# The second sort of a graph kernel's edges placed in two halves, its scatters begun in between, and 16 instead of 12 of their 28 pieces in the first stage

## The chip, the core and the metric

One core of one Trainium2 chip. The time is the device time of one launch in microseconds (us). Engines: PE (matmul), DVE (vector), ACT (scalar), POOL (GpSimd, which also issues the indirect DMAs), SP (issues plain DMAs).

## The reference, cut to what matters

```python
def reference(x, src, dst, ...):            # x [3125, 256], 50000 edges sorted by dst
    edge_index = jnp.stack([src, dst])
    x = x + _L0_gnn_ref(_layernorm(x), src, dst, ...)        # graph attention, sums over dst
    x = x + _L0_ffn_ref(_layernorm(x)[None], ...)[0]         # "slice" attention, no edges
    x = x + _L1_gnn_ref(_layernorm(x), edge_index, ...)      # messages over the edges, GRU
    x = x + _L1_ffn_ref(_layernorm(x)[None], ...)[0]         # 8 experts, top 2
    return x
# in _L1_gnn_ref the messages are summed by the other end of the edge, so that
# the kernel wants the same edges a second time, grouped by the node tile of src
```

## The kernel before

The work is cut into stages that follow each other: `setup`, `front`, `gat_edges`, `slice_attention`, `message_tables`, `message_edges`, `gated_update`, `experts`. Each is a block with one instruction stream per engine, and a barrier of all engines stands between two stages (`do`). So a stage lasts as long as its slowest stream, and what another stream has left over in it is lost.

Nodes lie in NT = 25 tiles of 128 rows, edges in a [128, EC = 392] array. `front` normalises the rows and multiplies them by the fused weights (PE `turn` and `project`, ACT `norm_row` and `keep_turned`, DVE `leave` for each tile), works out where each edge stands in the order by src, and computes a score of each edge (the "looks", DVE `hots`, `mark`, `pick` against PE `look`), then the running maxima (`scans`), and stores the edges' records (`rec_gat`), which `gat_edges` reads.

The second sort has three parts. DVE counts how many edges of each partition fall in each of the 25 buckets (`count(1)`). A matmul turns the counts into offsets (`off`). Then, for each bucket, four DVE instructions over all 392 columns mark its members, scan them with the offset as the start, multiply and add into `pos`. These four stand ahead of `leave(i)` of the same i. After the last bucket `pos` is cast to `pos_i`, and `positions_ready` lets POOL begin.

POOL then sends the edges (`send_edges`): 28 pieces of SEND = 14 columns. A piece is two small copies and 14 indirect scatters (L177) of 128 pairs of 8 bytes to the table `rec_src` in device memory. The pieces are dealt out to three stages by a line of constants: 12 to `front` (after `positions_ready`), 14 to `slice_attention`, 2 to `message_tables`. `message_edges` reads the table. Two buffers alternate, and a piece waits for the landing of the one two before it. At its end `send_edges` waits until all that it sent has landed. In `front`, `slice_attention` and `message_tables` the POOL stream has hardly anything else to do. In `gat_edges` and `message_edges` POOL gathers rows (L913, L1573).

Buckets are small integers in `bkt`; the scan, with `off` of the bucket as its start, gives each member the next free place.

Of the kernel before, what the change touches and what calls it, by code (L numbers as in the profile page):

```python
# [19 lines left out]
P = 128  # L20
N = 3125
NT = -(-N // P)
# [5 lines left out]
EC = 392  # L28
# [18 lines left out]
SEND = 14  # L47
# [6 lines left out]
BF = mybir.dt.bfloat16  # L54
assert LOOKS * LOOK == EC and LOOKS % 2 == 0 and PICKS * PICK == LOOK and PICK * NA * H1 <= 512

SENT_BY_SCORES, SENT_BY_SLICES, SENT_BY_MESSAGES = (0, 12), (12, 26), (26, EC // SEND)
assert EC % SEND == 0 and all(a % 2 == 0 == b % 2 for a, b in (SENT_BY_SCORES, SENT_BY_SLICES, SENT_BY_MESSAGES))
assert NT % U == 0 and EC % 28 == 0 and EREST < EC

# [98 lines left out]
        self.placed, self.scattering, self.sent = sem("send_placed"), sem("scattering"), [sem("sent0"), sem("sent1")]  # L159


def send_edges(pool, sender, table, first, last):

    nc, k, placed, sent = sender.k.nc, sender.k, sender.placed, sender.sent
    place, pair = sender.place, sender.pair
    with pool.Fori(0, (last - first) // 2) as g:
        for s in range(2):
            c = 2 * g + (first + s)

            pool.wait_ge(sent[s], 16 * SEND * g)  # L170
            nc.gpsimd.tensor_copy(place[:, s, :], k.pos_i[:, bass.ts(c, SEND)]).then_inc(placed, 1)
            nc.gpsimd.tensor_copy(pair[:, s, :, :].rearrange("p j c -> p (j c)"),
                                  k.edge_rec[:, bass.ts(c, 2 * SEND)]).then_inc(placed, 1)
            pool.wait_ge(placed, 4 * g + (2 * s + 2))
            pool.sem_inc(sender.scattering, 1)
            for j in range(SEND):
                nc.gpsimd.indirect_dma_start(  # L177
                    table[0:EP, :], bass.IndirectOffsetOnAxis(ap=place[:, s, j:j + 1], axis=0),
                    pair[:, s, j, :], None).then_inc(sent[s], 16)
    for s in range(2):  # L180
        pool.wait_ge(sent[s], 16 * SEND * (last - first) // 2)


def staggered(engine, stages):
# [221 lines left out]
def front(k):  # L406

    nc, t = k.nc, k.t
    ctx, sb, sem = phase(k)
    C = 2 * D + 2 * H1  # L410
    COLS, WIDE = LOOK * P, NA * H1
    SHARE = EC // 4
    with ctx:
        w_lin_t, w_gat = sb("w_lin_t", [P, KC, D]), sb("w_gat", [P, KC, D])
        b_col = sb("b_col", [P, KC])
# [8 lines left out]
        out = sb("out", [P, 4, D])  # L424

        bkt_i, bkt = sb("bucket_i", [P, EC], I32), sb("bucket", [P, EC])
        junk, scan, member, pos = (sb(n, [P, EC]) for n in ("junk", "scan", "member", "pos"))
        counts = sb("counts", [P, 2, NT])
        src_f = sb("src_f", [P, EC])
        small = sb("small", [P, 8])  # L430
        small_i = sb("small_i", [P, 8], I32)
        tot, off = sb("tot", [P, NT]), sb("off", [P, NT])
        grid, vrow = sb("grid", [NT, ST]), sb("vrow", [NT, P])
        starts = sb("starts", [P, ST])
        iota_q = sb("iota_q", [P, ST])
# [8 lines left out]
        low_f, high_f = sb("low_f", [P, EC]), sb("high_f", [P, EC])  # L444
        low_t = sb("low_t", [SHARE, 4, P], BF)
        near = sb("near", [P, LEVEL])
# [6 lines left out]
        sender = Sender(k, sb, sem)  # L453
# [10 lines left out]
        counted, ranked, sized, cum_ready, tiles_ready, grid_ready, table_ready = (  # L464
            sem(s) for s in ("counted", "ranked", "sized", "cum_ready", "tiles_ready", "grid_ready", "table_ready"))
# [3 lines left out]
        low_made, low_turned, low_kept, low_stored, positions_ready, parted, hot_made, looked, masked, picked = (  # L469
            sem(s) for s in ("low_made", "low_turned", "low_kept", "low_stored", "positions_ready", "parted",  # L470
                             "hot_made", "looked", "masked", "picked"))
        low_landed = [sem(f"low_landed{s}") for s in range(2)]

        with nc.Block() as block:
# [33 lines left out]
            @block.gpsimd  # L508
            def _(pool):
                nc.gpsimd.memset(k.el_er[:, NT * 2 * H1:], 0.0).then_inc(padded, 1)  # L510
                nc.gpsimd.memset(pos[:], 0.0).then_inc(padded, 1)
                nc.gpsimd.iota(iota_q[:], pattern=[[1, ST]], base=0, channel_multiplier=0,
                               allow_small_or_imprecise_dtypes=True).then_inc(numbered, 1)
                nc.gpsimd.iota(near[:], pattern=[[P, LEVEL]], base=0, channel_multiplier=1,
                               allow_small_or_imprecise_dtypes=True).then_inc(numbered, 1)
                pool.wait_ge(positions_ready, 1)
                send_edges(pool, sender, t["rec_src"], *SENT_BY_SCORES)

            @block.vector
            def _(dve):  # L520
                step = Steps(dve, dve_step)
# [4 lines left out]
                step(nc.vector.tensor_scalar(bkt_i[:], k.src_i[:], 7, None, ALU.arith_shift_right))  # L526
                step(nc.vector.tensor_copy(bkt[:], bkt_i[:]))

                def count(n):
                    for b in range(NT):  # L530
                        last = nc.vector.tensor_scalar(junk[:], bkt[:], float(b), 0.0, ALU.is_equal, ALU.add,
                                                       accum_out=counts[:, n, b:b + 1])
                        if b < NT - 1:
                            step(last)
                    last.then_inc(counted, 1)

                dve.wait_ge(k.x_loaded, 32)
                emit_norm(k, dve, st, mv, stats_ready, sqrt_ready, step)
                nc.vector.scalar_tensor_tensor(out=mv[:, 2, :], in0=mv[:, 0, :], scalar=-1.0, in1=mv[:, 4, :],
                                               op0=ALU.mult, op1=ALU.mult).then_inc(scaled, 1)  # L540
                count(1)

                step(nc.vector.tensor_copy(k.dst_f[:], k.dst_i[:]))
                step(nc.vector.tensor_copy(src_f[:], k.src_i[:]))
# [2 lines left out]
                step(nc.vector.tensor_copy(rec2[:, :, 1].bitcast(F32), src_f[:]))  # L547
                dve.wait_ge(ranked, 1)
                step(nc.vector.tensor_copy(tot[:], k.ps[:, 7, 0:NT]))
                step(nc.vector.tensor_tensor_scan(off[:], k.ones_e[:, 0:NT], tot[:], -1.0, ALU.mult, ALU.add))  # L550
                step(nc.vector.tensor_tensor(off[:], off[:], tot[:], ALU.subtract))
                step(nc.vector.tensor_tensor(off[:], off[:], k.ps[:, 7, 32:32 + NT], ALU.add))
                dve.wait_ge(w_ready, 1)
                dve.wait_ge(padded, 2)
                dve.wait_ge(numbered, 2)
# [1 line left out]
                def leave(i):  # L557
# [4 lines left out]
                    if i >= 4:  # L562
# [2 lines left out]
                    nc.vector.tensor_tensor(k.el_er[:, bass.ts(i, 2 * H1)], k.ps[:, bank + 1, 0:2 * H1],  # L565
                                            bias[:, D:], ALU.add).then_inc(added, 1)

                for i in range(NT):
                    step(nc.vector.tensor_scalar(member[:], bkt[:], float(i), None, ALU.is_equal))
                    step(nc.vector.tensor_tensor_scan(scan[:], k.ones_e[:], member[:], off[:, i:i + 1], ALU.mult, ALU.add))  # L570
                    step(nc.vector.tensor_tensor(member[:], member[:], scan[:], ALU.mult))
                    step(nc.vector.tensor_tensor(pos[:], pos[:], member[:], ALU.add))
                    leave(i)
                nc.vector.tensor_copy(k.pos_i[:], pos[:]).then_inc(positions_ready, 1)
                dve.wait_ge(added, NT)

                step(nc.vector.tensor_scalar(bkt_i[:], k.dst_i[:], 7, None, ALU.arith_shift_right))
                step(nc.vector.tensor_copy(bkt[:], bkt_i[:]))
                count(0)

                rec3 = rec[:].rearrange("p (j c) -> p j c", c=RW)
                nc.vector.tensor_copy(rec3[:, :, 0], k.src_i[:]).then_inc(rec_ready, 1)
# [99 lines left out]
                tail, head, first, final = (turned_ends[:, n, :] for n in range(4))  # L682
# [22 lines left out]
            def _(act):  # L705
                act.wait_ge(low_turned, 1)
                nc.scalar.copy(low_t[:], k.ps[0:SHARE, 7, :].rearrange("j (b p) -> j b p", p=P)).then_inc(low_kept, 1)
                emit_sqrt(k, act, mv, stats_ready, sqrt_ready)
# [32 lines left out]
            def _(pe):  # L741
                pe.wait_ge(low_made, 1)
                for b in range(4):
                    last = nc.tensor.transpose(k.ps[0:SHARE, 7, bass.ts(b, P)], low_f[:, b * SHARE:(b + 1) * SHARE], k.ident[:])
                last.then_inc(low_turned, 1)
# [1749 lines left out]
def graph(k, edges):  # L2495
# [18 lines left out]
    with nc.If(falls[0] != 0):  # L2514
        do(k, sort_pass, 0, P)
        do(k, sort_pass, 7, NT)
    do(k, front)
    do(k, gat_edges)

# [69 lines left out]
```

## Time and profile before

| | us |
|---|---|
| median of 3 runs | 2477.31 (2474.38 to 2480.9) |
| the profiled execution's own time | 2470.59 |
| its span, first to last instruction | 2468.9 |
| PE busy | 1822.0 (74%) |
| DVE busy | 1739.3 (70%) |
| POOL busy | 1428.8 (58%) |
| POOL, 392 scatters (L177) | 405.7, mean 1035 ns |
| mean granted TensorE clock | 0.855 of full speed |

The span is the sum of the stages; a share of busy time over all of it says little about one of them. Each has to be read by which stream ends last in it.

### The profile page before, as it was taken

What the parts mean: (1) busy time and instruction counts of PE and PEld (TensorE: products, weight loads), DVE (VectorE), ACT (ScalarE), POOL (GpSimd) and SP (SyncE); (2) the same over time, 40 slices, a digit from 0 to 9 for tenths busy, and PEclk for the clock granted to TensorE, in tenths of its full rate; (3) what the DMA queues carried; (4) which work ended last, traced back from release to release, by engine and by line L of the source; (5) the groups of instructions that cost most, each with busy time, mean ns of one, the idle gap of its engine ahead of it and who ended that gap; (6) DMA issues with size and microseconds to landing.
All of it is one profiled execution on the core that took longest, in us unless ns stands there. A gap on an engine that the chain in (4) does not pass through costs nothing. (4 is left out here: it accounts for less than half of the span.)

```text
span 2468.9 us, 50159 instructions
## 1 busy us (share of the span) xinstructions
PE 1822.0 (74%) x10697; PEld 1382.9 (56%) x10698; DVE 1739.3 (70%) x4095; ACT 556.9 (23%) x983; POOL 1428.8 (58%) x1496
## 2 busy tenths in 40 slices
PE   3939823888888883498727888888885999158993
PEld 2418722655555562265613666666663676158993
DVE  6988893777777777688335676777766566776664
ACT  1200000111111110122101333333331222116662
POOL 0057776777777772577763777777774110307881
PEclk8969965888888886599769999999998999568997
DMA  3102203444444442100001444334434000332225
GB/s 106 40 14 105 75 1 103 110 110 111 109 110 109 111 108 30 39 1 1 1 11 58 107 107 105 104 105 105 105 105 82 1 0 0 99 111 78 85 85 185
DMA packets 218842, 186.94 MB, mean 76 GB/s; under 512 B 152970, under 2 KB 182924, under 8 KB 218510
## 3 DMA queue, kind: packets, MB, share of 16 engines
q0 software_dynamic: 58624, 126.32, 18.4%
q1 hardware_dynamic: 157000, 56.55, 9.2%
q10 hardware_dynamic: 3142, 3.20, 0.4%
q8 instruction: 31, 0.51, 0.1%
q14 instruction: 45, 0.37, 0.1%
HBM read 160.22 MB, written 25.70 MB: 75 GB/s over the span
## 5 line engine op out<-in xcount | busy, mean ns | idle before, releaser
L1573 POOL DMA_INDIRECT p_rows<-tab_msg_rows,p_rec x416 | 397.6, 956 | 162.3 <-issue 125.8
L913 POOL DMA_INDIRECT p_rows<-tab_gat_rows,p_rec x416 | 409.3, 984 | 139.9 <-issue 125.2
L177 POOL DMA_INDIRECT tab_rec_src<-p_pair,p_place x392 | 405.7, 1035 | 137.8 <-issue 114.8
L1104 PE MATMUL banks<-p_msg,p_hot 128*128 128x264 f32 x832 | 315.9, 526 | 6.1 <-DVE p_acc L980 6.1
L1705 PE MATMUL banks<-large,p_hot_t 128*128 x832 | 210.1, 396 | 91.2 <-DVE p_msg L1613 82.1
L1624 DVE TENSOR_TENSOR large<-large,banks 128x257 f32 x416 | 173.8, 418 | 137.7 <-issue 114.3
L1705 PEld LDWEIGHTS banks<-large,p_hot_t 128*128 128x128 f32 x832 | 151.6, 192 | 148.8 <-issue 132.2
L1104 PEld LDWEIGHTS banks<-p_msg,p_hot 128*128 128x128 f32 x832 | 182.4, 248 | 93.1 <-DVE p_acc L980 59.1
L1715 PE MATMUL banks<-p_msg,p_hot 128*128 128x257 f32 x832 | 200.2, 383 | 4.1 <-DVE large L1624 4.1
L980 DVE TENSOR_TENSOR p_acc<-p_acc,banks 128x264 f32 x416 | 177.7, 427 | 32.3 <-issue 5.3
L1094 PEld LDWEIGHTS banks<-el_er,p_hot_t 128*128 128x128 f32 x832 | 107.4, 201 | 123.8 <-issue 123.4
L1046 ACT COPY p_hot_t<-banks 128x512 f32<-128x512 f32 x104 | 60.9, 585 | 470.3 <-PE banks L1083 239.9
L1094 PE MATMUL banks<-el_er,p_hot_t 128*128 x832 | 115.7, 266 | 67.9 <-issue 64.7
L1715 PEld LDWEIGHTS banks<-p_msg,p_hot 128*128 128x128 f32 x832 | 149.8, 191 | 23.8 <-ACT p_msg L1680 4.2
L1613 DVE TENSOR_TENSOR p_msg<-banks,p_rows 128x512 f32<-128x512 f32 x208 | 141.0, 687 | 19.5 <-DMA p_rows<-tab_msg_rows,p_rec 14.9
L836 PE MATMUL banks<-p_digits,p_hot_scans 128*128 128x104 bf16 x2352 | 121.2, 212 | 33.0 <-DVE p_el L646 17.6
L1680 ACT ACTIVATE p_msg<-p_msg 128x1024 f32<-128x1024 f32 x104 | 109.9, 1057 | 153.0 <-DVE p_msg L1613 151.7
L969 DVE TENSOR_TENSOR p_msg<-p_rows,p_msg 128x512 f32<-128x512 f32 x208 | 141.3, 684 | 3.5 <-DMA p_rows<-tab_gat_rows,p_rec 3.5
L836 PEld LDWEIGHTS banks<-p_digits,p_hot_scans 128*128 128x128 bf16 x2352 | 111.5, 99 | 43.8 <-DVE p_el L646 28.0
L2120 POOL DMA_INDIRECT p_rows<-tab_xn_rows,p_take x64 | 65.8, 1028 | 109.2 <-DVE p_take L2264 90.0
L937 DVE TENSOR_TENSOR p_hot<-iota,p_places 128x512 f32<-128x512 f32 x104 | 72.1, 694 | 77.4 <-issue 43.4
L1083 PE MATMUL banks<-ident,p_hot 128*128 128x128 f32 x416 | 70.3, 294 | 57.6 <-DVE p_hot L937 57.5
(467 smaller groups left out, 3864.3 us busy)
## 6 DMA issues: line engine op xcount, KB each, us to landing
p_low<-tab_low_rows SPq DMA_DIRECT2D x14, 896.0 KB
p_rec<-tab_rec_gat SPq DMA_DIRECT2D x416, 9.0 KB
p_rows<-tab_gat_rows,p_rec POOLq DMA_INDIRECT x416, 2.8
p_rec<-tab_rec_src SPq DMA_DIRECT2D x416, 1.0 KB
p_rows<-tab_msg_rows,p_rec POOLq DMA_INDIRECT x416, 2.7
tab_rec_src<-p_pair,p_place POOLq DMA_INDIRECT x392
p_w_l<-in_e_w SPq DMA_DIRECT2D x8, 512.0 KB, 8.8
p_w<-in_e_w SPq DMA_DIRECT2D x8, 512.0 KB
```

What stands on the lines that cost most here:

```text
L177: nc.gpsimd.indirect_dma_start(table[0:EP, :], bass.IndirectOffsetOnAxis(ap=place[:, s, j:j + 1], axis=0), pair[:, s, j, :], None).then_in ...
L836: last = nc.tensor.matmul(k.ps[:, g, bass.ts(n, WIDE)], hot[:, s, q, bass.ts(g * PICK + n, P)], digits[:, a, q, :], start=q == 0 and a == ...
L913: nc.gpsimd.indirect_dma_start(rows[:, s, :], None, t["gat_rows"][:, :], bass.IndirectOffsetOnAxis(ap=rec[:, s, 0:1], axis=0)).then_inc(ro ...
L969: nc.vector.tensor_tensor(msg[:, c, n:n + 2, 0:D].rearrange("p a (h d) -> p a h d", d=HD), rows[:, s:s + 2, :].rearrange("p a (h d) -> p a ...
L980: nc.vector.tensor_tensor(sums, sums, k.ps[:, 4 + n, 0:W], ALU.add).then_inc(added, 1)
L1094: last = nc.tensor.matmul(k.ps[:, 2 + c % 2, bass.ts(n, H1)], hot_t[:, c % 2, n, :], k.el_er[:, bass.ds(tile[n] * (2 * H1) + H1, H1)], sta ...
L1104: nc.tensor.matmul(k.ps[:, 4 + n, 0:W], hot[:, c * BATCH + n, :], msg[:, c, n, :], start=True, stop=True).then_inc(multiplied, 1)
L1573: nc.gpsimd.indirect_dma_start(rows[:, s, :], None, t["msg_rows"][:, :], bass.IndirectOffsetOnAxis(ap=rec[:, s, 0:1], axis=0)).then_inc(ro ...
L1613: last = nc.vector.tensor_tensor(msg[:, c % 2, 2 * h:2 * h + 2, 0:D], k.ps[:, 2 + h, :].rearrange("p (a b) -> p a b", b=D), rows[:, s0:s0 ...
L1624: nc.vector.tensor_tensor(sums, sums, k.ps[:, 4 + n, 0:W], ALU.add).then_inc(added, 1)
L1705: last = nc.tensor.matmul(k.ps[:, 2 + n // 2, bass.ts(n % 2, D)], hot_t[:, c % 2, n, :], k.source_part[:, bass.ds(tile[n] * D, D)], start= ...
L1715: nc.tensor.matmul(k.ps[:, 4 + n, 0:W], hot[:, c * BATCH + n, :], msg[:, c % 2, n, :], start=True, stop=True).then_inc(multiplied, 1)
```

## The change

It does four things. (1) The 28 pieces are dealt 16, 10, 2 instead of 12, 14, 2. (2) `count(1)` counts each half of the 392 columns by itself (50 instructions of 196 columns for 25 of 392), and one addition gives the whole. (3) The places of the first half of the columns are worked out for all 25 buckets first, then those of the second, whose offsets start where the first half's counts end. Two such half steps stand ahead of each `leave(i)`, so that the first half is finished ahead of `leave(12)`, and the second ahead of `leave(24)`. (4) `send_edges` is called twice in `front`: for the 14 pieces of the first half after the first `positions_ready`, and for 2 of the second half after the second. The first call still waits at its end for all that it sent.

```diff
-SENT_BY_SCORES, SENT_BY_SLICES, SENT_BY_MESSAGES = (0, 12), (12, 26), (26, EC // SEND)
+SENT_BY_SCORES, SENT_BY_SLICES, SENT_BY_MESSAGES = (0, 16), (16, 26), (26, EC // SEND)
...
-def send_edges(pool, sender, table, first, last):
+def send_edges(pool, sender, table, first, last, before=0):
...
-            pool.wait_ge(sent[s], 16 * SEND * g)
+            pool.wait_ge(sent[s], 16 * SEND * g + 8 * SEND * before)
...
     for s in range(2):
-        pool.wait_ge(sent[s], 16 * SEND * (last - first) // 2)
+        pool.wait_ge(sent[s], 8 * SEND * (last - first + before))
...
                 pool.wait_ge(positions_ready, 1)
-                send_edges(pool, sender, t["rec_src"], *SENT_BY_SCORES)
+                send_edges(pool, sender, t["rec_src"], SENT_BY_SCORES[0], HALF // SEND)
+                pool.wait_ge(positions_ready, 2)
+                send_edges(pool, sender, t["rec_src"], HALF // SEND, SENT_BY_SCORES[1], HALF // SEND - SENT_BY_SCORES[0])
...
-                count(1)
+                for n in range(2):
+                    count(part_counts[:, n, :], n * HALF, (n + 1) * HALF)
+                nc.vector.tensor_tensor(counts[:, 1, :], part_counts[:, 0, :], part_counts[:, 1, :], ALU.add).then_inc(counted, 1)
...
+                step(nc.vector.tensor_tensor(off[:, 1, :], off[:, 0, :], part_counts[:, 0, :], ALU.add))
...
+                def place(half, b):
+                    cols = slice(half * HALF, (half + 1) * HALF)
+                    step(nc.vector.tensor_scalar(member[:], bkt[:, cols], float(b), None, ALU.is_equal))
+                    step(nc.vector.tensor_tensor_scan(scan[:], k.ones_e[:, 0:HALF], member[:], off[:, half, b:b + 1],
+                                                      ALU.mult, ALU.add))
+                    step(nc.vector.tensor_tensor(member[:], member[:], scan[:], ALU.mult))
+                    step(nc.vector.tensor_tensor(pos[:, cols], pos[:, cols], member[:], ALU.add))
+                    if b == NT - 1:
+                        nc.vector.tensor_copy(k.pos_i[:, cols], pos[:, cols]).then_inc(positions_ready, 1)
+
                 for i in range(NT):
-                    step(nc.vector.tensor_scalar(member[:], bkt[:], float(i), None, ALU.is_equal))
-                    step(nc.vector.tensor_tensor_scan(scan[:], k.ones_e[:], member[:], off[:, i:i + 1], ALU.mult, ALU.add))
-                    step(nc.vector.tensor_tensor(member[:], member[:], scan[:], ALU.mult))
-                    step(nc.vector.tensor_tensor(pos[:], pos[:], member[:], ALU.add))
+                    for n in (2 * i, 2 * i + 1):
+                        place(n // NT, n % NT)
                     leave(i)
-                nc.vector.tensor_copy(k.pos_i[:], pos[:]).then_inc(positions_ready, 1)
```

On DVE, in the middle of `front`, the order before has for each tile one bucket of four instructions and the three of `leave`:

```order
L569 TENSOR_SCALAR p_member<-p_bucket 128x392
L570 SCALAR_TENSOR_TENSOR p_scan<-ones_e,p_off,p_member 128x392
L571 TENSOR_TENSOR p_member<-p_member,p_scan 128x392
L572 TENSOR_TENSOR p_pos<-p_pos,p_member 128x392
L560 TENSOR_TENSOR xs<-xs,banks 128x256
L564 TENSOR_TENSOR p_out<-banks,p_bias 128x256
L565 TENSOR_TENSOR el_er<-banks,p_bias 128x16
```

On DVE in the changed kernel, at the tile (the thirteenth) in which the first half is finished, the last half bucket of the first half, the cast that lets POOL begin, the first half bucket of the second half, and then `leave`:

```order
L575 TENSOR_SCALAR p_member<-p_bucket 128x196
L576 SCALAR_TENSOR_TENSOR p_scan<-ones_e,p_off,p_member 128x196
L578 TENSOR_TENSOR p_member<-p_member,p_scan 128x196
L579 TENSOR_TENSOR p_pos<-p_pos,p_member 128x196
L581 CAST pos_i<-p_pos 128x196
L575 TENSOR_SCALAR p_member<-p_bucket 128x196
L576 SCALAR_TENSOR_TENSOR p_scan<-ones_e,p_off,p_member 128x196
L578 TENSOR_TENSOR p_member<-p_member,p_scan 128x196
L579 TENSOR_TENSOR p_pos<-p_pos,p_member 128x196
L565 TENSOR_TENSOR xs<-xs,banks 128x256
L569 TENSOR_TENSOR p_out<-banks,p_bias 128x256
L570 TENSOR_TENSOR el_er<-banks,p_bias 128x16
```

Eight instructions of half the width stand where four stood, and the cast to `pos_i` has moved from behind the 25th tile to the 13th, with a second one in the 25th.

On POOL, at the end of `front`, the changed kernel has a second loop of two pieces (14 scatters each) behind the branch that closes the first; before, the stage's end (the branch and the barrier's ISA row) followed there:

```order
L166 COMPARE_AND_BRANCH
L166 UNCONDITIONAL_BRANCH
L171 COPY p_place<-pos_i 128x14
L172 COPY p_pair<-edge_rec 128x28
L177 DMA tab_rec_src<-p_pair,p_place 50176x2 x14
L171 COPY p_place<-pos_i 128x14
L172 COPY p_pair<-edge_rec 128x28
L177 DMA tab_rec_src<-p_pair,p_place 50176x2 x14
```

The first loop runs 7 times instead of 6, and the one in `slice_attention` 5 times instead of 7.

## Rows read from the trace of the kernel before

**Rows 1.** Timeline, end of the first stage: start us, us, engine, line, operation.

```profile
368.95 3.42 DVE L702 TENSOR_TENSOR p_rec<-p_hot_scans 128x3136 f32<-128x3136 f32 x1
372.47 0.36 SPq L505 DMA_DIRECT2D tab_rec_gat<-p_rec  x1
...
393.33 0.95 POOL L177 DMA_INDIRECT tab_rec_src<-p_pair,p_place  x1 [0.30 <-issue]
401.62 0.34 SPq L896 DMA_DIRECT2D p_bias<-in_gat_bias  x1
```

**Rows 2.** Timeline, end of `slice_attention` and start of the stage after it.

```profile
1248.89 0.43 DVE L1308 TENSOR_TENSOR xs<-xs,p_b_out 128x256 f32 x1
...
1270.32 0.96 POOL L177 DMA_INDIRECT tab_rec_src<-p_pair,p_place  x1 [0.30 <-issue]
...
1280.46 1.28 ACT L144 ACT_TABLE_LOAD   x1 [39.39 <-PEq L104]
```

**Rows 3.** Timeline, end of `gat_edges`, which DVE ends, and the next stage's first.

```profile
1004.95 0.42 DVE L1036 TENSOR_TENSOR xs<-xs,p_top 128x256 f32<-128x256 f32 x1
...
1006.80 0.20 POOL L1191 MEMSET p_w_q<- 128x128 f32 x1 [63.25 <-POOLq L104]
```

**Rows 4.** Timeline of POOL, the first copy of pieces 1, 12, 13 and 23.

```profile
139.89 0.37 POOL L171 COPY p_place<-pos_i 128x14 int32 x1 [118.38 <-DVE pos_i L574]
...
375.73 0.21 POOL L171 COPY p_place<-pos_i 128x14 int32 x1
1007.50 0.19 POOL L171 COPY p_place<-pos_i 128x14 int32 x1
...
1196.89 0.20 POOL L171 COPY p_place<-pos_i 128x14 int32 x1
```

**Rows 5.** Timeline of DVE in `front`: the count, the offsets, one tile, the cast.

```profile
34.29 0.55 DVE L531 TENSOR_SCALAR_CACHE_REDUCE p_junk<-p_bucket 128x392 f32<-128x392 f32 x1
...
49.27 0.36 DVE L543 CAST dst_f<-dst_i 128x392 f32<-128x392 int32 x1
...
51.08 0.21 DVE L550 TENSOR_TENSOR_SCAN p_off<-ones_e,p_tot 128x25 f32<-128x25 f32 x1
51.33 0.19 DVE L551 TENSOR_TENSOR p_off<-p_off,p_tot 128x25 f32<-128x25 f32 x1
...
56.56 0.42 DVE L560 TENSOR_TENSOR xs<-xs,banks 128x256 f32<-128x256 f32 x1 [2.16 <-PE banks L806]
...
57.31 0.35 DVE L569 TENSOR_SCALAR p_member<-p_bucket 128x392 f32<-128x392 f32 x1
57.70 1.03 DVE L570 TENSOR_TENSOR_SCAN p_scan<-ones_e,p_off,p_member 128x392 f32<-128x392 f32 x1
58.77 0.57 DVE L571 TENSOR_TENSOR p_member<-p_member,p_scan 128x392 f32<-128x392 f32 x1
59.37 0.57 DVE L572 TENSOR_TENSOR p_pos<-p_pos,p_member 128x392 f32<-128x392 f32 x1
59.97 0.42 DVE L560 TENSOR_TENSOR xs<-xs,banks 128x256 f32<-128x256 f32 x1
...
60.73 0.35 DVE L569 TENSOR_SCALAR p_member<-p_bucket 128x392 f32<-128x392 f32 x1
...
139.19 0.35 DVE L574 CAST pos_i<-p_pos 128x392 int32<-128x392 f32 x1
```

**Rows 6.** Timeline of POOL: one scatter beside the DVE scans over columns 8 apart.

```profile
341.33 1.43 POOL L177 DMA_INDIRECT tab_rec_src<-p_pair,p_place  x1 [0.30 <-issue]
```

**Rows 7.** The gathers' line in `gat_edges`: duration ns min/median/max, and time to landing.

```profile
L913 POOL DMA_INDIRECT p_rows<-tab_gat_rows,p_rec x416: 942/946/1446, 407.8 to 942.6; - x139
...
DMA to landing us min/median/max: 2.7/2.8/7.3
```

**Rows 8.** Stretches: us, busy us (count) of PE, PEld, DVE, ACT, POOL; clock; DMA share; GB/s.

```profile
80.00:100.00 20.00, 19.90 (x74) 9.65 (x72) 19.20 (x42) 5.60 (x12) 0.00 (x0) 1.00 0.12 39
...
1100.00:1196.00 96.00, 76.83 (x337) 50.64 (x335) 68.39 (x127) 21.84 (x44) 70.20 (x81) 0.85 0.02 1
```

More of the change, by code:

```diff
@@ L173, in send_edges @@
                                   k.edge_rec[:, bass.ts(c, 2 * SEND)]).then_inc(placed, 1)
-            pool.wait_ge(placed, 4 * g + (2 * s + 2))
+            pool.wait_ge(placed, 4 * g + (2 * s + 2 + 2 * before))
             pool.sem_inc(sender.scattering, 1)
@@ L411, in front @@
     COLS, WIDE = LOOK * P, NA * H1
-    SHARE = EC // 4
+    SHARE, HALF = EC // 4, EC // 2
+    assert SENT_BY_SCORES[0] < HALF // SEND < SENT_BY_SCORES[1] and HALF % SEND == 0
     with ctx:
@@ L426, in front @@
         bkt_i, bkt = sb("bucket_i", [P, EC], I32), sb("bucket", [P, EC])
-        junk, scan, member, pos = (sb(n, [P, EC]) for n in ("junk", "scan", "member", "pos"))
+        junk, pos = sb("junk", [P, EC]), sb("pos", [P, EC])
+        scan, member = sb("scan", [P, HALF]), sb("member", [P, HALF])
+        part_counts = sb("part_counts", [P, 2, NT])
         counts = sb("counts", [P, 2, NT])
@@ L431, in front @@
         small_i = sb("small_i", [P, 8], I32)
-        tot, off = sb("tot", [P, NT]), sb("off", [P, NT])
+        tot, off = sb("tot", [P, NT]), sb("off", [P, 2, NT])
         grid, vrow = sb("grid", [NT, ST]), sb("vrow", [NT, P])
@@ L527, in _, with count @@
                 step(nc.vector.tensor_copy(bkt[:], bkt_i[:]))
-                def count(n):
+                def count(into, first, past):
                     for b in range(NT):
[L531 to L535, printed above, removed]
+                        step(nc.vector.tensor_scalar(junk[:, first:past], bkt[:, first:past], float(b), 0.0, ALU.is_equal,
+                                                     ALU.add, accum_out=into[:, b:b + 1]))
                 dve.wait_ge(k.x_loaded, 32)
@@ L549, in _ @@
                 step(nc.vector.tensor_copy(tot[:], k.ps[:, 7, 0:NT]))
-                step(nc.vector.tensor_tensor_scan(off[:], k.ones_e[:, 0:NT], tot[:], -1.0, ALU.mult, ALU.add))
-                step(nc.vector.tensor_tensor(off[:], off[:], tot[:], ALU.subtract))
-                step(nc.vector.tensor_tensor(off[:], off[:], k.ps[:, 7, 32:32 + NT], ALU.add))
+                step(nc.vector.tensor_tensor_scan(off[:, 0, :], k.ones_e[:, 0:NT], tot[:], -1.0, ALU.mult, ALU.add))
+                step(nc.vector.tensor_tensor(off[:, 0, :], off[:, 0, :], tot[:], ALU.subtract))
+                step(nc.vector.tensor_tensor(off[:, 0, :], off[:, 0, :], k.ps[:, 7, 32:32 + NT], ALU.add))
+                step(nc.vector.tensor_tensor(off[:, 1, :], off[:, 0, :], part_counts[:, 0, :], ALU.add))
                 dve.wait_ge(w_ready, 1)
@@ L578, in _ @@
                 step(nc.vector.tensor_copy(bkt[:], bkt_i[:]))
-                count(0)
+                count(counts[:, 0, :], 0, EC)
+                dve.sem_inc(counted, 1)
                 rec3 = rec[:].rearrange("p (j c) -> p j c", c=RW)
```

## Prediction

> **What bounds the kernel now.** Stages with a barrier between them call for one question each: whose last instruction is the latest? I read the timeline of each engine around the stage ends, then the timeline of POOL through the three stages that scatter, then DVE's through the first stage, then stretches for the clock.
>
> At the end of `front` DVE has finished at 372.4 (368.95 + 3.42), and SP issues the store of the edge records at 372.47. POOL goes on scattering until 394.28 (393.33 + 0.95), and the next stage begins at 401.62 [rows 1]. POOL is the last stream in this stage, by 21.9 us over DVE. In `slice_attention` it is the same: DVE ends at 1249.32, POOL at 1271.28, the next stage begins at 1280.46 [rows 2]. How long a barrier takes where DVE is the last is seen at the end of `gat_edges`: from 1005.37 to 1006.80, 1.4 us [rows 3]. After a last scatter it takes 7.3 us in the first stage and 9.2 us in the other, so that 5.9 to 7.8 us go to the landing of the last scatters and what POOL does behind them [rows 1 to 3]. `message_tables` has 2 pieces before and after, and I leave it alone. In the two edge stages POOL gathers, which the change doesn't touch.
>
> So both stages that the change touches end with POOL, and the gain and loss are counted on POOL's stream until DVE's is the longer one.
>
> What a piece costs: in the first stage 12 pieces take 139.89 to 394.28, 254.4 us or 21.2 each. In the other stage 14 pieces take 1007.50 to 1271.28, 18.8 each, and the last four 1196.89 to 1271.28, 74.4 us or 18.6 each [rows 1, 2, 4]. The difference, 254.4 − 12 × 18.6 = 31 us, is time that DVE's work in `front` costs POOL (a scatter beside DVE's scans over columns 8 apart takes 1.43 us [rows 6] for 0.96 beside nothing [rows 2]).
>
> **The change part by part.**
>
> *Counting in halves.* Before, 25 instructions take 34.29 to 49.27, 0.60 each [rows 5]. Of it the width matters for 196 columns at the rate of the two-input instructions: 0.57 at 392 columns and 0.19 at 25 [rows 5], 1.04 ns a column, so half the width saves 0.20. 50 × 0.40 = 20.0 for 15.0, with the addition +5.3 us. The matmuls of the counts, and all PE's projections behind them, start that much later, as do the offsets. The first product, which DVE awaits at 56.56 [rows 5], comes at 61.9. The added instruction for the second half's offsets (some 0.2) is hidden in that wait of 2.16 us.
>
> *Placing in halves.* A bucket takes 57.31 to 59.97, 2.66 us, and `leave` 0.76 to 60.73 [rows 5], a period of 3.41 (24 of them reach 139.19 from 57.31). Half the width saves 0.44 on the scan (1.03 at 392 columns, 0.21 at 25), 0.20 on each of the two others (0.57, 0.19), and some 0.09 on the first (0.35; its width of 25 is taken at 0.17, near the 0.19 of the others): 0.93 in all. A half bucket is then 1.73, two are 3.46, and the period is 3.41 + 0.80 = 4.21 us. Tile 1 begins at 61.9 + 0.75 = 62.6, tile 12 at 62.6 + 11 × 4.21 = 108.9, and its first half bucket ends at 110.6. From the start of the cast to POOL's first copy it takes 0.70 (139.19 to 139.89 [rows 4, 5]). POOL begins at 111.3, 28.6 us sooner. All 25 tiles are done at 62.6 + 24 × 4.21 + 0.3 = 163.9, 24.7 us later than 139.19.
>
> *What the later DVE covers.* PE is busy 19.90 of 20 us in this stretch, at a clock of 1.00 [rows 8]; a period of 4.21 gives it 0.8 us of slack a tile. Should its clock fall to the 0.85 of the other stage [rows 8], a tile would take it 3.4 / 0.85 = 4.0, still hidden. Everything of DVE behind the placing shifts by 24.7 us: the store of the records is issued at 397. Before, it had landed by the stage's end, 29 us behind its issue at most; 397 + 29 = 426 is ahead of POOL's end below. So the 24.7 us of DVE cost nothing as such. If POOL didn't cover them, they would cost some 3 us beyond the present end (397.1 against 394.3).
>
> *Four more pieces in `front`.* They come at POOL's end, beside no other work: +74.4 us, from the last four of the other stage. The 31 us that DVE's looks and scans cost POOL stay, since POOL runs beside all of them as before.
>
> *Scatters beside the placing.* Between 111.3 and 163.9 POOL issues 30 to 41 scatters, which had no DVE placing beside them. The trace has none such. From below: 0, since the gathers run beside contiguous DVE instructions of two inputs in `gat_edges` at a median of 946 ns, 4 above the least [rows 7]. From above: each is held as beside the scans of rows 6, 0.47, or 14 us. Scans fill 2 × 0.59 of 4.21 us, 28%, and the rest is of the unharmful kind; 0.28 of 14 is 4, and I take 5.
> The Trainium skill (SBUF — State Buffer, "Who interferes with whom") has a rule: DVE's `tensor_tensor` with both inputs in SBUF takes only the read side of the port that it shares with GpSimd, descriptor generation needs the write side, and only copies, casts and `tensor_scalar` in the two-port modes shut it out. The trace agrees for the gathers of rows 7, and differs for rows 6. By that rule this term would be 0 or 1, and the sum 4 or 5 us less.
>
> *The wait in the middle.* The first call waits at its end for the landing of its scatters, then a new loop begins. Nothing else is queued on POOL but the last two pieces. It can cost nothing at least, and 7.8 at most (what a stage's end shows above 1.4). A gather lands in 2.8 us [rows 7]; with the loop's exit and entry I take 5.
>
> *Front together.* −28.6 + 74.4 + 5 + 5 = +55.8 us: POOL ends at about 450.
>
> *Four pieces fewer in `slice_attention`.* POOL ends its scatters at 1196.89 instead of 1271.28 [rows 2, 4], and even with 7.8 us of landing it is done by 1205. Then DVE's end at 1249.32 is the last: the barrier after it is 1.4, the next stage begins at 1250.7 instead of 1280.46. −29.7 us: of 74.4 us taken from POOL's stream only 29.7 come off the stage, as the DVE and PE chain lies right behind it.
>
> *Sum.* +55.8 − 29.7 = +26 us. The profiled execution took 2470.6 us (2468.9 of span and 1.7 around it), and would take 2497. The median of the three runs is 6.7 us above it, and the timed runs are what is compared, so I set it on the median: 2477.3 + 26 = **2503 us**, 1.05% slower. About 0.3% (7.4 us) is what a measurement of this kernel can tell from no change.
>
> **The rivals.**
>
> *The placing holds the scatters.* If contiguous scans and the multiplications hold a scatter like the strided scans do, the term is 14 instead of 5, and the wait in the middle 7.8: +38, 2515 us. For it speaks that the DVE is busy without a gap in this stretch (19.20 of 20 us [rows 8]); against it the gathers of rows 7.
>
> *Half the width is half the cost.* If the fixed part of DVE's instructions were hidden, POOL would begin 14 us sooner (5.3 of the count, 11.6 × 0.80 of the placing): +12, 2489 us. The rows of 25 columns speak against it. To come to no change POOL would have to begin 26 us sooner still, at 85.
>
> *The clock in `slice_attention`.* This one ends on the other side. That stage's clock is 0.85, with PE busy 76.83 of 96 us [rows 8]. Now that POOL no longer sets its end, the PE chain does, and a full clock in it would count. Over the 190 us from 1007 to 1196 PE is busy some 153 us; 15% of that is 23 us, if all of PE's work is on the path. Then +26 − 23 = +3, 2480 us, no change. It decides from a mean clock of about 0.97 up. A stage that starts 56 us later meets the same instructions; for the rival speaks only that the clock of such a stretch needn't be the same each time, against it that three runs lie within 0.26%.
>
> *The scatters of the first stage are covered anyway*, so that only the 29.7 us of the other stage are seen: that would give 2448. It would need another stream that ends at 394 or later now; the latest other sign of work is the store of the records issued at 372.47 [rows 1], and POOL's 16 pieces still end at 430 or more by any price above. I count it as all but excluded.
>
> **How the numbers follow.** My forecast (+16 to +33 us) 0.72; the placing holds the scatters 0.12; half the cost 0.06; the clock 0.05; covered or something else that makes it faster 0.03; 0.02 for larger losses. Lowest and highest of the sum: both unknown terms at nothing give +16 (2493), both at their upper ends +38 (2515). With 3 us for the spread of a median of runs at each side, and a little of the half-cost case, the range is 2488 to 2519. Slower 0.92, within 0.3% 0.05, faster 0.03.
>
> **What the profile after would show.** The cast of the first half at about 110.6, POOL's first copy at 111, the second cast near 163; DVE's last of `front` near 397; POOL's last scatter near 450, the next stage at 457. A hole of about 5 us between the 14th and 15th piece. `slice_attention` shorter by 30 us, ended by DVE, with 1.4 us behind it. Wrong would be: a first stage that is not some 56 us longer, pieces that cost well under 20 us in it, or a `slice_attention` whose DVE chain has moved.

## The result, and the profile after

| | before | after |
|---|---|---|
| median us | 2475.85 (2473.37 to 2480.9, 4 runs) | 2542.19 (2539.32 to 2544.45, 4 runs) |
| ratio | | 1.0265, 95% interval 1.0245 to 1.0285 |
| span of the profiled execution | 2468.9 | 2537.6 |
| mean granted TensorE clock | 0.855 | 0.836 |

The change costs 66 us (2.65%). I had forecast +26 and a range up to 2519; the sign was right, the size far off. The end of the first stage, on the timelines of DVE, SP and POOL after (compare [rows 1]):

```profile
395.96 3.43 DVE L715 TENSOR_TENSOR p_rec<-p_hot_scans 128x3136 f32<-128x3136 f32 x1
399.49 0.36 SPq L508 DMA_DIRECT2D tab_rec_gat<-p_rec  x1
...
446.55 0.96 POOL L177 DMA_INDIRECT tab_rec_src<-p_pair,p_place  x1 [0.30 <-issue]
...
459.08 0.34 SPq L909 DMA_DIRECT2D p_bias<-in_gat_bias  x1
```

POOL ends this stage still, at 447.51, and the next begins at 459.08, 57.5 us later than before. Now the end of `gat_edges` (compare [rows 3]) and of `slice_attention` (compare [rows 2]), from the timeline of all engines:

```profile
1108.67 0.43 DVE L1049 TENSOR_TENSOR xs<-xs,p_top 128x256 f32<-128x256 f32 x1
1110.52 0.40 SPq L149 DMA_DIRECT2D p_w_fx<-in_w_fx  x1
...
1299.77 0.96 POOL L177 DMA_INDIRECT tab_rec_src<-p_pair,p_place  x1 [0.30 <-issue]
...
1349.91 0.42 DVE L1321 TENSOR_TENSOR xs<-xs,p_b_out 128x256 f32 x1
1351.24 0.90 SPq L149 DMA_DIRECT2D p_w<-in_w_t  x2
```

`slice_attention` lasts from 1110.52 to 1351.24, 240.7 us for 273.7, and DVE ends it, 50 us behind POOL. But `gat_edges` lasts from 459.08 to 1110.52, 651.4 us, where it took 605.2 (401.62 to 1006.8). That is +46.3 us in a stage of whose source not a line is changed. Between neighbouring first rows of the stages:

| stage | before | after | |
|---|---|---|---|
| `front` | 381.5 | 438.9 | +57.4 |
| `gat_edges` | 605.2 | 651.4 | +46.3 |
| `slice_attention` | 273.7 | 240.7 | −32.9 |
| `message_tables` | 70.7 | 70.3 | −0.4 |
| `message_edges` | 544.1 | 544.0 | −0.1 |
| the rest | 573.6 | 572.0 | −1.5 |

The groups of lines of DVE in `gat_edges` show where it waits. Before, and then after (line engine op names shapes xcount | busy us, mean ns | idle before us and its releasers):

```profile
L937 DVE TENSOR_TENSOR p_hot<-iota,p_places 128x512 f32<-128x512 f32 x104 | 72.1, 694 | 77.4 <-issue 43.4 <-PE banks L1104 34.0
```

```profile
L950 DVE TENSOR_TENSOR p_hot<-iota,p_places 128x512 f32<-128x512 f32 x104 | 72.2, 694 | 118.9 <-issue 80.3 <-PE banks L1117 38.6
```

The instructions are as many and as long; the idle time is 41.5 us more, and 37 of that is "issue": DVE waited for nothing that the profile shows. On the timeline of DVE after, these are single holes of nearly the same size (4.7 to 5.0 us) at the same instruction, one each time the loop over the edges goes back to its start, ten in all:

```profile
694.00 0.69 DVE L982 TENSOR_TENSOR p_msg<-p_rows,p_msg 128x512 f32<-128x512 f32 x1
699.60 0.69 DVE L950 TENSOR_TENSOR p_hot<-iota,p_places 128x512 f32<-128x512 f32 x1 [4.91 <-issue]
```

The same instruction of the kernel before stands at the same place of the loop behind a hole of 1.1 us:

```profile
620.52 0.69 DVE L937 TENSOR_TENSOR p_hot<-iota,p_places 128x512 f32<-128x512 f32 x1 [1.14 <-issue]
```

So it is 3.8 us more a turn, 38 us in ten turns, which is the "issue" of the group; most of the other 8 to 9 us of the stage are DVE's waits for PE, which are longer too ("<-PE" in the group: 38.6 us for 34.0). Another row that differs is the DMA queue that fetches instructions. The DMA view of this stage before (queue: packets, MB, share of 16 engines), then after:

```profile
q14 instruction: 8, 0.07, 0.0%
```

```profile
q14 instruction: 59, 0.48, 0.3%
```

The packets are 8,192 bytes. In the 6 us around the hole above there are three:

```profile
q14 instruction: 3, 0.02, 1.4%
```

The view doesn't name the engine for which a packet is fetched, but the times do tell. In the kernel before this queue has no packet from 484.1 to 910.1 us, while the loop goes back ten times. After, it has 50 from 557 to 1014 us, five for each of the ten turns. DVE's own instructions (the trace has the branches too, which the views leave out) show the branch back at 694.08 and the next instruction at 697.78, 3.7 us later; before it is 618.43 and 618.70. The fetches begin at 694.89. So in the changed kernel DVE's loop is fetched again on each turn, and DVE stands while that happens. The experiments ask why.

### The profile page after: what moved, and what is told of

It is laid out like the page before. It is cut to its first block and busy times, and to the rows that moved or that the text cites. A ratio compares the mean times of both kernels' runs of the same rounds, so it can differ in the third digit from the quotient of the medians.

```text
span 2537.6 us, 50307 instructions
## 1 busy us (share of the span) xinstructions
PE 1865.6 (74%) x10697; PEld 1419.9 (56%) x10698; DVE 1756.7 (69%) x4248; ACT 556.5 (22%) x983; POOL 1435.6 (57%) x1496
## 5 line engine op out<-in xcount | busy, mean ns | idle before, releaser
L926 POOL DMA_INDIRECT p_rows<-tab_gat_rows,p_rec x416 | 416.2, 1001 | 159.7 <-issue 120.1
L1117 PE MATMUL banks<-p_msg,p_hot 128*128 128x264 f32 x832 | 306.0, 513 | 5.4 <-DVE p_acc L993 5.4
L1718 PE MATMUL banks<-large,p_hot_t 128*128 x832 | 217.8, 407 | 51.2 <-DVE p_msg L1626 33.9
L1117 PEld LDWEIGHTS banks<-p_msg,p_hot 128*128 128x128 f32 x832 | 187.6, 253 | 88.0 <-DVE p_acc L993 55.9
L1728 PE MATMUL banks<-p_msg,p_hot 128*128 128x257 f32 x832 | 213.2, 396 | 20.9 <-DVE large L1637 20.9
L1107 PEld LDWEIGHTS banks<-el_er,p_hot_t 128*128 128x128 f32 x832 | 117.5, 216 | 113.0 <-issue 112.1
L1728 PEld LDWEIGHTS banks<-p_msg,p_hot 128*128 128x128 f32 x832 | 151.4, 195 | 51.7 <-DVE large L1637 31.6
L1096 PE MATMUL banks<-ident,p_hot 128*128 128x128 f32 x416 | 84.7, 339 | 122.7 <-DVE p_hot L950 121.9
L1107 PE MATMUL banks<-el_er,p_hot_t 128*128 x832 | 123.6, 275 | 68.2 <-issue 65.9
L1626 DVE TENSOR_TENSOR p_msg<-banks,p_rows 128x512 f32<-128x512 f32 x208 | 135.8, 685 | 20.4 <-DMA p_rows<-tab_msg_rows,p_rec 15.2
L1096 PEld LDWEIGHTS banks<-ident,p_hot 128*128 128x128 f32 x416 | 60.5, 182 | 125.2 <-DVE p_hot L950 90.0
```

The lines of the kernel that those rows point to most:

```text
L926: nc.gpsimd.indirect_dma_start(rows[:, s, :], None, t["gat_rows"][:, :], bass.IndirectOffsetOnAxis(ap=rec[:, s, 0:1], axis=0)).then_inc(ro ...
L1096: last = nc.tensor.transpose(k.ps[:, c % 2, bass.ts(n, P)], hot[:, c * BATCH + n, :], k.ident[:])
L1107: last = nc.tensor.matmul(k.ps[:, 2 + c % 2, bass.ts(n, H1)], hot_t[:, c % 2, n, :], k.el_er[:, bass.ds(tile[n] * (2 * H1) + H1, H1)], sta ...
L1117: nc.tensor.matmul(k.ps[:, 4 + n, 0:W], hot[:, c * BATCH + n, :], msg[:, c, n, :], start=True, stop=True).then_inc(multiplied, 1)
L1718: last = nc.tensor.matmul(k.ps[:, 2 + n // 2, bass.ts(n % 2, D)], hot_t[:, c % 2, n, :], k.source_part[:, bass.ds(tile[n] * D, D)], start= ...
L1728: nc.tensor.matmul(k.ps[:, 4 + n, 0:W], hot[:, c * BATCH + n, :], msg[:, c % 2, n, :], start=True, stop=True).then_inc(multiplied, 1)
```

## The experiments

Each kernel was compared with the kernel before on the same chip; stage lengths are from the profiles.

| kernel | median us | ratio (95%) | `front` | `gat_edges` | `slice_a.` | fetches in `gat_edges` / `message_edges` |
|---|---|---|---|---|---|---|
| before | 2475.85 | | 381.5 | 605.2 | 273.7 | 8 / 10 |
| after | 2542.19 | 1.0265 (1.0245–1.0285) | 438.9 | 651.4 | 240.7 | 59 / 60 |
| before, 128 memsets | 2474.53 | 0.9995 (0.9986–1.0005) | 382.4 | 606.3 | 274.6 | 8 / 10 |
| after, 128 memsets | 2540.05 | 1.026 (1.0234–1.0285) | 440.4 | 649.2 | 241.4 | 59 / 60 |
| before dealt 16, 10, 2 | 2522.43 | 1.0182 (1.0158–1.0207) | 462.9 | 607.1 | 243.0 | 8 / 10 |
| halves 14, 12, 2, 128 memsets | 2500.26 | 1.0096 (1.007–1.0121) | 399.5 | 648.0 | 242.5 | 59 / 60 |
| before, 64 memsets | 2505.65 | 1.0117 (1.0093–1.014) | 381.4 | 642.0 | 274.4 | 59 / 59 |
| after, 96 memsets | 2501.14 | 1.0106 (1.0089–1.0123) | 441.2 | 607.3 | 240.3 | 8 / 10 |
| halves 14, 12, 2, 96 memsets | 2458.32 | 0.9932 (0.9915–0.9948) | 402.8 | 605.0 | 240.1 | 8 / 10 |
| before, 16 memsets | 2478.19 (1 run) | | 387.3 | 606.8 | 274.5 | 9 / 60 |
| after, 96 memsets, one flow | 2492.26 | 1.0064 (1.0046–1.0082) | 432.5 | 607.3 | 240.8 | 8 / 10 |
| before dealt 14, 12, 2 | 2484.82 | 1.0031 (1.0018–1.0045) | 421.4 | 606.9 | 243.2 | 8 / 10 |

**Position, or number of scatters?** The halves put 128 more instructions on DVE ahead of `gat_edges` by the source. So 128 memsets of one column were put behind the last instruction of `front` in both kernels (the other counts below stand at the same place):

```diff
                 nc.vector.tensor_tensor(rec3[:, :, 2 + H1:].bitcast(F32), f3, b3, ALU.max).then_inc(rec_ready, 1)
+                for n in range(128):
+                    nc.vector.memset(junk[:, n:n + 1], 0.0)
```

> The kernel before with 128 one-column memsets of DVE added behind its last instruction of the first stage; nothing else. In the changed kernel gat_edges takes 651 us instead of 605, DVE stands idle 4.9 us at each turn of its loop, and the records of the instruction queue show 59 fetches there instead of 8. The changed kernel has 128 DVE instructions more ahead of that loop. Theory 1 (the place of DVE's loop in the instruction stream: shifted by 128 instructions it no longer stays in what the engine holds and is fetched again at each turn): gat_edges 651 us, the whole 46 us slower, though no scatter and no wait is changed. Theory 2 (something of the scatters, of their number or of the two halves, or of the time at which the stage starts, slows gat_edges): 605 us in gat_edges, the whole within 0.3% of before, since 128 memsets of under 0.15 us lie beside POOL's last 22 us or so.

> The changed kernel with the same 128 one-column memsets of DVE at the end of the first stage, 256 instructions of shift in all against before. Theory 1, with a block of fetching of 256 instructions (two of the 8 KB fetches of the trace, at 64 bytes an instruction): the loop lies in its blocks as before, gat_edges is back at 605 us, the whole about 25 us slower than before instead of 66. If the block is another, 128 more shift need not mend it. Theory 2: gat_edges stays at 651 us, the whole 66 us slower.

Neither moved: 8 fetches in the one, 59 in the other. In this form my theory was wrong. The rival was tried by dealing the pieces 16, 10, 2 in the kernel before, with nothing halved:

```diff
-... = (0, 12), (12, 26), (26, EC // SEND)
+... = (0, 16), (16, 26), (26, EC // SEND)
```

> The kernel before with the pieces dealt 16, 10, 2, and no halves. By the prediction's terms the first stage grows by four pieces at POOL's end, 74.4 us, slice_attention gives 30 to 33 back, no instruction of DVE is added: +42 to +45 us. Theory 1: gat_edges stays at 605 us. Theory 2 (the number of scatters or the later start of the stage slows gat_edges): 651 us there, +88 us in all.

`gat_edges` took 607.1 us with 8 fetches: the pieces have no part in it. The first stage grew by 81.5 us for 4 × 18.6 = 74.4; of the 7 us above, 4.6 lie between its last scatter and the next stage (11.9 us for 7.3 [rows 1]), and 2.1 are POOL's later start (142.00 for 139.89). Then the halves without the second loop on POOL, 14, 12 and 2 pieces:

```diff
                 pool.wait_ge(positions_ready, 1)
                 send_edges(pool, sender, t["rec_src"], SENT_BY_SCORES[0], HALF // SEND)
-                pool.wait_ge(positions_ready, 2)
-                send_edges(pool, sender, t["rec_src"], HALF // SEND, SENT_BY_SCORES[1], HALF // SEND - SENT_BY_SCORES[0])
```

> The changed kernel with the pieces dealt 14, 12, 2, so that all of the first half and nothing of the second goes in the first stage (one call, no wait in the middle), and with the 128 memsets. By the prediction's terms POOL ends its scatters at about 403 and the stage ends near 411 instead of 401.6 (the store of the records, issued at 399.5, ends about there too, and the memsets behind it lie beside both), slice_attention ends with DVE and gives the full 30 to 33 back although it has 12 pieces (12 x 18.8 = 226 of its 241 us), the rest is the same: about 20 to 24 us faster than before by theory 1 with its block of 256 instructions, 22 to 26 us slower if the padding doesn't mend gat_edges.

59 fetches and 648.0 us. So it follows the halves on DVE, whatever POOL does. Its first stage is 18 us longer, though POOL's last scatter ends at 404.2. The store of the records is issued at 399.7 and the next stage begins at 419.8, 20 us on; in the run with 96 memsets below it is 402.99 and 422.89, 20 us again. The store itself is 11 of the 20: in the run with 96 memsets it has landed at 414.23. The last scatters land beside it, at 414.41, 8.2 us behind the last one's end. Then POOL's DRAIN, an instruction that the views leave out, takes 7.0 us.

**The period.** The count from the source was wrong. In the finished program each accumulating count is two instructions (the timeline has them as two rows as well):

```profile
40.70 0.36 DVE L536 TENSOR_SCALAR_CACHE_REDUCE p_junk<-p_bucket 128x196 f32<-128x196 f32 x1
40.98 0.08 DVE L536 DVE_READ_ACCUMULATOR p_junk<-p_bucket 128x1 f32 x1
```

and the change has 25 more of them, so that the loop stands 153 instructions later (155 with two more branch labels), and 281 later with the padding. An instruction is 64 bytes in the program, a fetch 8,192 bytes, so 128 instructions. My 128 memsets had moved the loop by exactly one block, back to the same place against the blocks: the one count that tells nothing. The loop of `gat_edges` is 333 instructions, that of `message_edges` 324, and it begins 1307 behind the first. Either touches three blocks or four, by where it begins: the first touches three if it begins at most 51 instructions into a block (51 + 333 is three blocks), the second if at most 60, and 1307 is ten blocks and 27 instructions. No run shows how many instructions stand ahead of the program, so one number is free. If the first loop begins 27 to 33 instructions into a block in the kernel before, all results so far fit: the second loop then stays in three blocks up to 33, and 153 more (a block and 25) bring the first into four from 27 up. Four runs were then forecast by this rule (fetched anew where the loop touches four blocks, kept where three): 64 and 16 memsets in the kernel before, 96 in the changed one and in the one with 14, 12 and 2.

> The kernel before, with 64 one-column memsets on VectorE behind the last instruction of the first stage (nothing is left out of the computation). In the finished program an accumulating count is two instructions, so the changed kernel puts the loop of the edge stage 155 instructions later on VectorE and not 128, and its fetches are of 8 KB, 128 instructions of 64 bytes. Theory A (place of the loop against those blocks): the loop of 333 instructions is free of fetches where it touches three blocks and is fetched anew on each turn where it touches four. Counted so, shifts of 0 and 128 touch three and 155 and 283 touch four, which is what the runs showed; a shift of 64 touches four in both edge stages. Then gat_edges takes 648 to 651 us (605 before), with about 59 fetches in place of 8, message_edges has about 60 fetches and the same length, and the time is 2518 us (2516 to 2523). Theory B (something else in the halves' code slows the edge stage: the scatters' second loop, the buffers' places, the counts): 2476 us, 8 fetches.

> The kernel before with 16 memsets at the same place (nothing left out). Theory A: the loop of gat_edges still touches three blocks, that of message_edges, which stands elsewhere against them, now touches four. So gat_edges stays at 605 to 606 us with 8 fetches, message_edges goes from 10 to about 60 fetches at the same length, and the time stays at 2476 us. Theory B: 8 and 10 fetches in the two stages.

> The changed kernel, with 96 one-column memsets on VectorE behind the last instruction of the first stage (nothing left out). Theory A: with the loop shifted by 155 + 96 = 251 instructions it touches three blocks again, in both edge stages: gat_edges 606 us in place of 651, 8 fetches, time 2542 - 44 = 2498 us (2495 to 2502). Theory B: 2541 us, 59 fetches.

> The two halves with the pieces shared out 14, 12 and 2 over the three stages and one call of the scatters, as in the run at 2500.3 us, with 96 memsets in place of 128 (nothing left out). Theory A: gat_edges 606 us, the first stage 18 us longer than before and slice_attention 31 us shorter as in that run, so 2475.9 + 18 - 31 + 1 = 2463 us less what is left of gat_edges' 43: between 2456 and 2465. Theory B: 2500 us.

All four counts of fetches came out so, and with them the rule fits both loops at all seven shifts (0, 16, 64, 128, 153, 249 and 281 instructions). Of the times, that of the 64 memsets missed its range (2505.65 us for 2516 to 2523). 64 memsets of one column make the kernel before slower by 1.2%, with all of it in `gat_edges` (642.0), and 96 take 41 us off the changed one. The DVE group with 64 memsets in the kernel before, counted over nearly the whole stage (100 of 104):

```profile
L939 DVE TENSOR_TENSOR p_hot<-iota,p_places 128x512 f32<-128x512 f32 x100 | 69.4, 694 | 112.4 <-issue 71.6 <-PE banks L1106 40.8
```

and in the changed one with 96:

```profile
L952 DVE TENSOR_TENSOR p_hot<-iota,p_places 128x512 f32<-128x512 f32 x104 | 72.1, 693 | 77.8 <-issue 40.2 <-PE banks L1119 37.6
```

It is the row of before again. With 64 memsets the hole is shorter (presumably because the blocks' edges lie elsewhere in the loop; no run separates that), and the loss is 36.8 us, less than the 43 I had expected:

```profile
546.20 0.69 DVE L939 TENSOR_TENSOR p_hot<-iota,p_places 128x512 f32<-128x512 f32 x1 [3.65 <-issue]
```

The 16 memsets tell the two loops apart. The first stays in three blocks, the second goes to four: 9 fetches and 60, with `message_edges` at 544.0 us. That stage doesn't pay for its fetches, because POOL's gathers set its end. Their group there, before and after:

```profile
L1573 POOL DMA_INDIRECT p_rows<-tab_msg_rows,p_rec x416 | 397.6, 956 | 162.3 <-issue 125.8 <-DMA p_rec<-tab_rec_src 36.4
```

```profile
L1586 POOL DMA_INDIRECT p_rows<-tab_msg_rows,p_rec x416 | 397.9, 956 | 162.1 <-issue 126.5 <-DMA p_rec<-tab_rec_src 35.6
```

In `gat_edges` the same group goes from 14.7 to 39.7 us of waiting for `p_rec`, whose buffers DVE frees late:

```profile
L926 POOL DMA_INDIRECT p_rows<-tab_gat_rows,p_rec x416 | 416.2, 1001 | 159.7 <-issue 120.1 <-DMA p_rec<-tab_rec_gat 39.7
```

The Trainium skill (Runtime: NRT & Kernel Launch, "Instruction fetch mechanics") says that a taken branch whose target is no longer in the engine's small window of instructions forces a fetch before execution goes on. The trace agrees: 3.7 us between the branch and the next instruction where there are fetches, 0.3 where there are none. It describes blocks of 16 KiB and a window of two; the measurement decides for this engine: packets of 8 KB, a pattern that repeats after 128 and not only 256 instructions (8 and 59 fetches for 0 and 153, the same for 128 and 281), and no fetch in ten turns of a loop that touches three blocks. (The other instruction queue, q8, has packets of 16 KiB; for which engine isn't shown.)

**The wait in the middle.** The changed kernel with 96 memsets, without the wait for all landed scatters at the end of the first call:

```diff
-    for s in range(2):
+    for s in range(2) if end else ():
         pool.wait_ge(sent[s], 8 * SEND * (last - first + before))
```

> The changed kernel with 96 memsets (as in the run at 2501.1 us), and without the wait for all landed scatters between the first half's pieces and the two that follow; the wait for the second half's places stays (nothing left out). Theory W (the idle time of 7.7 us ahead of piece 15 is that wait and the loop's end): the gap shrinks to the 0.1 us that stands between other pieces, the first stage from 441 to 434 us, the time to 2494 us (2491 to 2497). Rival (a new loop's start and the fetch of its instructions make the gap, not the landed scatters): the gap stays 5 us or more and the time at 2499 to 2501 us.

With the wait, the 15th piece's first copy in this kernel's profile is

```profile
412.86 0.20 POOL L171 COPY p_place<-pos_i 128x14 int32<-128x14 int32 x1 [8.75 <-issue]
```

and without it, right behind the scatter before:

```profile
403.61 0.96 POOL L177 DMA_INDIRECT tab_rec_src<-p_pair,p_place  x1 [0.30 <-issue]
404.56 0.21 POOL L171 COPY p_place<-pos_i 128x14 int32<-128x14 int32 x1
```

The first stage is 8.7 us shorter, the time 9 (2501.14 to 2492.26, measured apart). The new loop's start is free; the landing is the price. And the landing is slow because the store of the edge records is under way: in the changed kernel as it was predicted, the store's packets start from 400.34 to 409.25 us, the last scatters of the first half, issued until 402.73, land at 409.83, and the DMA engines are busy through the wait (last two columns: share, GB/s):

```profile
402.80:410.40 7.60, 0.00 (x0) 0.00 (x0) 0.00 (x0) 0.00 (x0) 0.00 (x0) 0.50 0.72 298
```

At the end of the first stage in the kernel before, with no store beside them, the last scatters land 1.2 us behind the last one's end (395.43 for 394.28).

**What the halves are worth.** The kernel before dealt 14, 12 and 2:

> The kernel before, places not halved, with the pieces shared out 14, 12 and 2 (nothing left out). It tells what the halves are worth at this share. By the step of 18.6 us a piece: first stage +37 us, and +42 if the stage's end is again 4.6 us farther from the last scatter, as in the run with 16, 10 and 2; slice_attention -31 as in the run at 2500.3 us; gat_edges 606 us with 8 fetches. So 2482 to 2488 us, 24 to 30 us above the run with halves and 96 memsets. A rival in which the earlier start of the scatters is worth nothing, since the first stage then waits for its score records anyway, gives the same 2458 us for both.

2484.82 us (front +39.9, `slice_attention` −30.5), for 2458.32 with the halves and the loop in three blocks: the halves bring some 26 us at this share, as the same deal changes a loss of 0.3% into a gain of 0.7%. At 16, 10, 2 they bring some 20 (2522.43 to 2501.14, measured apart). This 2458.32 is the fastest seen, 18 us below the kernel before.

## Why the prediction was wrong

Failed: **"In the two edge stages POOL gathers, which the change doesn't touch."** The sum had no term for `gat_edges`, and it is +46.3 us, 70% of the loss. The change doesn't touch its code, but moves it. The bound of 2519 had no room for that; none of my four rivals was it, and larger losses had a chance of 0.02. With the loop back in three blocks the changed kernel takes 2501.14 us, 2 from the 2503 forecast, so the rest of the sum nearly holds, in part because its misses cancel. Step by step:

- *Counting and placing in halves.* DVE awaited its first product until 61.80 (61.9 forecast); POOL began at 111.62 (111.3 forecast), at once behind the first half's cast. Right:

```profile
111.62 0.47 POOL L171 COPY p_place<-pos_i 128x14 int32 x1 [90.10 <-DVE pos_i L581]
...
131.26 0.21 POOL L171 COPY p_place<-pos_i 128x14 int32 x1
150.36 0.21 POOL L171 COPY p_place<-pos_i 128x14 int32 x1
169.17 0.20 POOL L171 COPY p_place<-pos_i 128x14 int32 x1
```

- *Scatters beside the placing*, forecast 5: three pieces take 57.55 us, 1.8 over 3 × 18.6. DVE's contiguous work costs a scatter almost nothing, so the reading by the gathers of [rows 7] was the better one, and the rival that the placing holds them is out.
- *The wait in the middle*, forecast 5: 7.7. That this is near the bound of 7.8 is luck. The bound was the end of `slice_attention`, of which the landing is 1.1 us and the rest POOL's DRAIN of 6.9; here there is no DRAIN, and the scatters land late beside the store, which the term left out.

```profile
410.42 0.20 POOL L171 COPY p_place<-pos_i 128x14 int32<-128x14 int32 x1 [7.68 <-issue]
```

- *Four more pieces*: POOL's last scatter ended at 447.51 (450 forecast), but the next stage came 11.6 us behind it, where [rows 1] have 7.3. So +57.5 for +55.8, with two misses that cancel: POOL's end is +53.2, and the stretch behind it 4.3 longer. That stretch is POOL's DRAIN at the stage's end, in which no engine works and no DMA moves data:

```profile
448.90:458.10 9.20, 0.00 (x0) 0.00 (x0) 0.00 (x0) 0.00 (x0) 0.00 (x0) 0.50 0.00 0
```

It grows with the pieces that the stage has sent: in the first stage 4.7 us for 12, 7.0 for 14, 9.2 to 9.3 for 16; in `slice_attention` 2.3, 4.6 and 6.9 us for 10, 12 and 14. The prediction carried the stretch of 12 pieces over to 16, so four more pieces cost 4.5 us more than their scatters. What POOL does in it no row shows.
- *The later DVE* costs nothing as long as POOL is longer: right at 16 pieces. For the case that POOL doesn't cover it I had given "some 3 us"; with 14 pieces and the halves the first stage is 18 to 21 us longer. That term was taken from DVE's end and left out what follows it: the store, 11 us from issue to landing, the last scatters that land no sooner than it, and POOL's DRAIN of 7.0 us behind them.
- *`slice_attention`*, forecast −29.7, measured −32.9: DVE ends it, as said, 0.9 us ahead of the next stage, but 239.8 us behind its start for 242.5 before. In the first 238 us of the stage the granted clock is 0.86 before and 0.88 after, with nearly the same matmuls done:

```profile
1007.00:1245.00 238.00, 197.07 (x830) 134.88 (x831) 156.36 (x318) 53.63 (x105) 175.70 (x206) 0.86 0.06 11
```

```profile
1111.00:1349.00 238.00, 198.05 (x844) 136.47 (x844) 158.12 (x321) 53.61 (x105) 139.96 (x162) 0.88 0.05 11
```

This isn't shown to be the change's doing. The kernel before with 64 memsets, whose `slice_attention` is the old one, has 0.88 in the same stretch too, and its DVE chain takes 238.8 us; over all the profiles the chain takes 238.8 to 243.5 us. So the 3 us lie within what this stage does from one execution to the next, and the rival of the clock (23 us) didn't come.

## What to carry to other kernels

Instructions added ahead of a loop can slow the loop without touching it. So when a change adds or removes instructions on an engine with loops of hundreds of instructions, count them in the finished program (an accumulating instruction is two), work out by how much each later loop moves against the 128-instruction blocks (where the blocks begin, only runs can tell), and look at the instruction queue's packets per stage: a few mean the loop is kept, five a turn mean it is fetched anew. A control with padding must not use a multiple of the block. And a gain that a change brings can hide behind such a loss: here 41 us of 66 were the place of a loop, and the halves as such were worth some 20 to 26.

## What the runs showed of the hardware

- Where DVE's loop of 333 instructions touches four blocks of 8 KB by the count above, DVE stands 3.7 to 5.0 us at each branch back, for 1.1 where it touches three, and the stage is 3.7 to 4.6 us longer per turn; five fetches a turn, two or three of them inside the hole. 64 memsets that do nothing cost 29 us, 96 gained 41.
- The same fetches in `message_edges` (60 for 10) cost nothing, since POOL's stream is the longer one there.
- POOL's DRAIN at the end of a stage of scatters grows by some 2.3 us for every two pieces (28 scatters) above ten: 2.3 us for 10, 4.6 to 4.7 for 12, 6.9 to 7.0 for 14, 9.2 to 9.3 for 16. A stage that sends 2 has 2.3 us as well.
- Scatters land 1.2 us behind the last one's end with no other transfer beside them, and 7 to 8 us while a store of 3.5 MB is under way.
- A scatter on POOL takes 0.95 us beside DVE's contiguous scans and multiplications, and 1.43 to 1.55 beside its scans over strided columns.
